# Attention products per head, new slots for the side work, and another order of the first loads in a fused mixer and feed-forward kernel

**Profiler page.** One profiled execution on the slowest core, in us unless ns is written; L12 is line 12 of the kernel. 1 busy time (PEld: TensorE's weight loads), 2 busy tenths in 40 slices (PEclk: granted clock), 3 DMA queues, 4 the chain that ended last, 5 costly groups with the idle time before them and its releaser, 6 DMA issues.

```text
span 1219.5 us, 18540 instructions
## 1 busy us (share of the span) xinstructions
PE 1195.0 (98%) x5968; PEld 630.9 (52%) x5968; DVE 987.7 (81%) x1981; ACT 671.4 (55%) x1395; POOL 307.6 (25%) x730
## 2 busy tenths in 40 slices
PE   7989999999999999999999999999999999999997
PEld 6878644455445554455445444454445444454443
DVE  7998999998999999996997779966996789845231
ACT  5863744677446753676346554565346545465242
POOL 0013312152123412052122413142213313132101
PEclk9999999999999999999999999999999999999999
DMA  6678410323112410313112210221120311010000
GB/s 223 221 201 170 156 36 9 140 94 98 35 54 104 156 45 10 104 53 104 35 36 87 96 35 16 99 69 53 35 99 23 104 27 35 27 52 1 1 35 35
DMA packets 51866, 91.81 MB, mean 75 GB/s; under 512 B 8896, under 2 KB 28608, under 8 KB 50880
## 3 DMA queue, kind: packets, MB, share of 16 engines
q1 hardware_dynamic: 50048, 86.01, 22.0%
q0 software_dynamic: 1728, 4.72, 2.2%
HBM read 65.99 MB, written 25.19 MB: 75 GB/s over the span
## 4 chain that ended last, share of the span: by engine, by line
PE 80%; DVE 7%; issue 4%; POOL 3%; ACT 3%; DMA 1%; SPq 0%; DVEq 0%; POOLq 0%; ACTq 0%
PE ps_up L638 13%; PE ps_up L637 13%; PE ps_gate L637 13%; PE ps_gate L638 13%; PE ps_down L656 11%; PE ps_down L655 11%; PE ps_y L598 2%; PE ps_x L580 2%; DVE h L1229 1%; DVE l L1229 1%; DVE hid L1229 1%; PE ps_x L559 1%; PE ps_down L806 1%; POOL rs L1158 1%; DMA q_scratch<-keys 1%
## 5 line engine op out<-in xcount | busy, mean ns | idle before, releaser
L655 PE MATMUL ps_down<-w,hid 128*128 128x512 f16 x768 | 291.3, 379 | 0.5 <-DVE hid L1612 0.3
L656 PE MATMUL ps_down<-w,hid 128*128 128x512 f16 x768 | 291.5, 380 | 0.0
L637 PE MATMUL ps_up<-x_hi,w 128*128 128x512 f16 x760 | 288.4, 379 | 0.3 <-DVE h_f L1625 0.3
L638 PE MATMUL ps_gate<-x_lo,w 128*128 128x512 f16 x760 | 288.5, 380 | 0.0
L638 PE MATMUL ps_up<-x_lo,w 128*128 128x512 f16 x760 | 288.5, 380 | 0.0
L637 PE MATMUL ps_gate<-x_hi,w 128*128 128x512 f16 x760 | 288.4, 380 | 0.0
L1102 ACT ACTIVATE h_f<-ps_gate 128x512 f32<-128x512 f32 x192 | 114.2, 595 | 262.0 <-PE ps_gate L638 260.4
L1625 DVE SCALAR_TENSOR_TENSOR h_f<-ps_up,h_f 128x512 f32<-128x512 f32 x192 | 132.1, 688 | 114.3 <-PE ps_up L638 105.3
L1094 ACT ACTIVATE hid<-h_f 128x512 f16<-128x512 f32 x192 | 119.7, 623 | 29.8 <-DVE h_f L1625 29.5
L1612 DVE TENSOR_TENSOR hid<-h_f,hid 128x512 f16<-128x512 f32 x192 | 131.0, 682 | 0.6 <-ACT hid L1094 0.3
L637 PEld LDWEIGHTS ps_up<-x_hi,w 128*128 128x128 f16 x760 | 74.2, 98 | 90.5 <-DVE h_f L1625 0.8
(11 more groups left out here) (247 smaller groups left out, 1768.1 us busy)
## 6 DMA issues: line engine op xcount, KB each, us to landing
xt<-x_tok SPq DMA_DIRECT2D x64, 256.0 KB, 2.7
out<-x SPq DMA_DIRECT2D x64, 256.0 KB, 2.1
xa<-x_chan SPq DMA_DIRECT2D x28, 515.0 KB, 7.3
xb<-x_chan SPq DMA_DIRECT2D x7, 2060.0 KB, 8.4
w<-weights POOLq DMA_DIRECT2D x12, 384.0 KB, 9.1
att<-den SPq DMA_DIRECT2D x32, 129.5 KB, 2.7
q_in<-q_scratch SPq DMA_DIRECT2D x7, 518.0 KB, 4.4
h_in<-h_scratch SPq DMA_DIRECT2D x7, 518.0 KB, 5.4
```

What stands on the lines that cost most here:

```text
L637: pe.matmul(ps_gu[k % 2][g][:, :], w, x1_hi[:, b, c, :], start=(c == 0), stop=False)
L638: mm = pe.matmul(ps_gu[k % 2][g][:, :], w, x1_lo[:, b, c, :], start=False, stop=(c == NC - 1))
L655: pe.matmul(ps_d[t % 2][:, :], h_hi[:, k, t * P:(t + 1) * P], w, start=(k == 0), stop=False)
L656: mm = pe.matmul(ps_d[t % 2][:, :], h_lo[:, k, t * P:(t + 1) * P], w, start=False, stop=(k == NH - 1))
```

**Starting point.**

| what | value |
|---|---|
| median of 3 runs | 1220.02 us (1219.98 to 1220.81) |
| profiled execution | 1221.28 us |
| its span in the trace | 1219.5 us |
| TensorE matmul (PE) busy | 1195.0 us, 98% |
| VectorE (DVE) busy | 987.7 us, 81% |
| ScalarE (ACT) busy | 671.4 us, 55% |
| GpSimd (POOL) busy | 307.6 us, 25% |
| granted TensorE clock, mean | 0.997 |

**Computes.**

```python
def mixer(x):                       # dwconv: 4 taps along the sequence, per channel
    low, highs = x, []
    for _ in range(2):              # analysis: two levels, each halves the sequence
        highs.append(dwconv(low, g_filter)[:, ::2])
        low = dwconv(low, h_filter)[:, ::2]
    h = low.reshape(B, N, 16, 32)   # linear attention on the low band
    q = k = elu(h) + 1
    kv = einsum('bnhd,bnhe->bhde', k, h)        # one 32x32 block per head
    z = k.sum(axis=1)
    low = einsum('bnhd,bhde->bnhe', q, kv) / (einsum('bnhd,bhd->bnh', q, z) + 1e-6)
    for h in reversed(highs):       # synthesis
        low = dwconv(repeat(low, 2), h_synth) + dwconv(repeat(h, 2), g_synth)
    return layer_norm(x + low) * gamma + beta

x = layernorm(x + mixer(x))
out = layernorm(x + ffn(x))         # silu(x @ wg.T) * (x @ wu.T) @ wd.T
```

**Modification.** It has three parts. The products of keys and values are made per head (32x32 blocks, stacked on 128 partitions, 128 columns for all four chunks) instead of per chunk (128x128); `kv_sum` shrinks from 512 to 128 columns, and the mask is laid over a broadcast of it. The pieces in `BESIDE` get other slots and another order, in the table as a whole; the pieces themselves are the same. And the first slice of x is loaded in the order of chunks 0, 3, 1, 2.

```diff
 BESIDE = {
-    (0, 0): [(NOW, "norm1", 4), (ANA, "low1", 0), (NOW, "xbeta", 4), (LATE, "keys", 0), (FIRST, "xb", 0)],
...
-    (0, 5): [(LATE, "kv", 0), (LATE, "kv_add", 0), (NOW, "normx", 4), (ANA, "low1_taps", (1, 2)), (NOW, "normq", 5)],
-    (0, 6): [(NOW, "norm1", 6), (NOW, "norm3", 4), (FIRST, "high1", 1), (FIRST, "high1_taps", (1, 1)),
-             (FIRST, "high1_taps", (1, 2)), (FIRST, "high1_taps", (1, 3))],
...
+    (0, 0): [(LATE, "keys", 0), (FIRST, "xb", 0), (NOW, "norm1", 4)],
...
+    (0, 5): [(LATE, "kv", 0), (ANA, "band2", 0), (NOW, "normq", 5), (LATE, "kv_add", 0), (NOW, "xbeta", 7),
+             (NOW, "norm3", 4), (LATE, "blocks", 0)],
+    (0, 6): [(NOW, "normx", 5), (NOW, "norm1", 6), (NOW, "norm1q", 6), (ANA, "low1_taps", (1, 2)),
+             (FIRST, "high1", 1), (FIRST, "high1_taps", (1, 1)), (FIRST, "high1_taps", (1, 2)),
+             (FIRST, "high1_taps", (1, 3))],
...
-        kv_sum = sb("kv_sum", [P, NC * P])
+        kv_sum = sb("kv_sum", [P, NC * HEAD])
...
-            for c in (3, 0, 1, 2):
+            for c in (0, 3, 1, 2):
                 sp.dma_start(xb[:, c, :], x_chan[:, 0, c, :]).then_inc(ld_x0[c], 16)
...
+            def kv_products(bank, turned_kv):
+
                 for c in range(NC):
                     for n in range(2):
-                        mm = pe.matmul(ps_x[:, c * P:(c + 1) * P], kvt[:, c, n * P:(n + 1) * P],
-                                       kvt[:, c, (2 + n) * P:(3 + n) * P], start=(n == 0), stop=(n == 1))
-                mm.then_inc(kv_ready, 1)
+                        for h in range(CHUNK_HEADS):
+                            at = h * HEAD
+                            mm = pe.matmul(bank[at:at + HEAD, c * HEAD:(c + 1) * HEAD],
+                                           turned_kv[:, c, n * P + at:n * P + at + HEAD],
+                                           turned_kv[:, c, (2 + n) * P + at:(2 + n) * P + at + HEAD],
+                                           start=(n == 0), stop=(n == 1))
+                return mm
+
+            def kv(a, batch, _):
+
+                pe.wait_ge(turn_out, NC * (a + 1))
+                kv_products(ps_x, kvt).then_inc(kv_ready, 1)
...
-                V.tensor_tensor(kv_sum[:, :], ps_x[:, :], kv_sum[:, :], ALU.add).then_inc(kv_added, 1)
+                V.tensor_tensor(kv_sum[:, :], ps_x[:, 0:NC * HEAD], kv_sum[:, :], ALU.add).then_inc(kv_added, 1)
...
-                V.tensor_tensor(kv_blocks[:, :, :], kv_sum[:, :].rearrange("p (c n) -> p c n", c=NC),
-                                mask[:, None, :].to_broadcast([P, NC, P]), ALU.mult).then_inc(blocks_step, 1)
+                V.tensor_tensor(kv_blocks[:, :, :].rearrange("p c (h n) -> p c h n", n=HEAD),
+                                kv_sum[:, :].rearrange("p (c n) -> p c n", c=NC)[:, :, None, :].to_broadcast(
+                                    [P, NC, CHUNK_HEADS, HEAD]),
+                                mask[:, None, :].to_broadcast([P, NC, P]).rearrange("p c (h n) -> p c h n", n=HEAD),
+                                ALU.mult).then_inc(blocks_step, 1)
```

More of the change, by code:

```diff
@@ L74 @@
-    (0, 4): [(LATE, "turn", 2), (ANA, "low1_taps", (1, 1)), (FIRST, "high1", 0), (FIRST, "high1_taps", (0, 1)),
-             (FIRST, "high1_taps", (0, 2)), (FIRST, "high1_taps", (0, 3)), (LATE, "turn", 3), (NOW, "norm2", 5)],
-    (0, 5): [(LATE, "kv", 0), (LATE, "kv_add", 0), (NOW, "normx", 4), (ANA, "low1_taps", (1, 2)), (NOW, "normq", 5)],
-    (0, 6): [(NOW, "norm1", 6), (NOW, "norm3", 4), (FIRST, "high1", 1), (FIRST, "high1_taps", (1, 1)),
-             (FIRST, "high1_taps", (1, 2)), (FIRST, "high1_taps", (1, 3))],
@@ new lines @@
+    (0, 1): [(NOW, "xbeta", 4), (NOW, "norm1q", 4), (NOW, "centre", 4), (ANA, "low1_taps", (0, 1)), (ANA, "low1", 0),
+             (NOW, "norm2", 4), (ANA, "low1_taps", (0, 2))],
+    (0, 2): [(NOW, "norm1", 5), (NOW, "normq", 4), (NOW, "norm1q", 5), (NOW, "centre", 5)],
+    (0, 3): [(NOW, "xbeta", 5), (ANA, "low1", 1), (ANA, "low1_taps", (0, 3)), (LATE, "turn", 0), (LATE, "turn", 1),
+             (NOW, "norm2", 5), (NOW, "xbeta", 6)],
+    (0, 4): [(NOW, "normx", 4), (LATE, "turn", 2), (ANA, "low1_taps", (1, 1)), (LATE, "turn", 3), (FIRST, "high1", 0),
+             (FIRST, "high1_taps", (0, 1)), (FIRST, "high1_taps", (0, 2)), (FIRST, "high1_taps", (0, 3))],
@@ new lines @@
+    (0, 5): [(LATE, "kv", 0), (ANA, "band2", 0), (NOW, "normq", 5), (LATE, "kv_add", 0), (NOW, "xbeta", 7),
[3 more added lines that the diff above has]
+             (FIRST, "high1_taps", (1, 3))],
+    (0, 7): [(NEXT, "synth1a", (0, 0)), (NOW, "norm1", 7), (NEXT, "synth1a", (0, 1)), (NOW, "norm3", 5),
+             (NEXT, "xbeta", 0)],
@@ new lines @@
+    (0, 8): [(NEXT, "synth2", 0), (ANA, "xa", 0), (NOW, "centre", 6), (ANA, "low1_taps", (1, 3))],
+    (0, 9): [(NOW, "norm1q", 7), (NEXT, "bands", 0), (NEXT, "synth2_high", 0), (ANA, "band2", 1),
+             (NEXT, "dens_add", 0)],
+    (0, 10): [(NEXT, "dens", 0), (NEXT, "xbeta", 1), (NEXT, "attend_kv", 0), (NOW, "norm2", 6)],
+    (0, 11): [(NEXT, "attend", 0), (NOW, "centre", 7)],
+    (0, 12): [(NOW, "z_mean", (0, 0)), (ANA, "xa", 1), (NEXT, "synth1a", (1, 0))],
+    (0, 12.5): [(NEXT, "synth2", 1)],
@@ new lines @@
+    (0, 13): [(NOW, "normq", 6), (NOW, "normx", 6), (NOW, "z_mean", (0, 1))],
+    (0, 13.5): [(NEXT, "synth2_low", 0), (NOW, "norm2", 7), (ANA, "band2", 2), (NEXT, "synth2_high", 1)],
+    (0, 14): [(NEXT, "synth1a", (1, 1)), (NOW, "square", (0, 0)), (NOW, "store", (0, 0)), (NOW, "norm3", 6)],
+    (0, 14.5): [(NEXT, "attend", 1), (NEXT, "synth1a", (2, 0)), (NOW, "square", (0, 1)), (NEXT, "attend_kv", 1),
+                (NEXT, "synth2_low", 1)],
+    (0, 15): [(NOW, "normq", 7), (NEXT, "attend_kv", 2), (NOW, "normx", 7), (NOW, "norm3", 7)],
@@ new lines @@
+    (0, 15.5): [(NEXT, "synth1b", (0, 0)), (NOW, "store", (0, 1)), (NOW, "store", (0, 2)), (NEXT, "synth1a", (2, 1))],
+    (0, 16): [(NEXT, "synth1b", (0, 1)), (NOW, "square", (0, 2)), (NEXT, "synth2", 2)],
+    (1, 0): [(NEXT, "synth1b", (1, 0)), (NOW, "store", (0, 3)), (NEXT, "synth2_high", 2), (NEXT, "synth1a", (3, 0))],
+    (1, 1): [(NEXT, "attend", 2), (NOW, "normalise", (0, 0)), (NEXT, "synth1b", (1, 1)), (NOW, "z_mean", (0, 2)),
+             (NOW, "z_scale", (0, 0))],
+    (1, 2): [(NEXT, "synth2", 3), (NOW, "z_scale", (0, 1)), (NEXT, "synth1a", (3, 1))],
@@ new lines @@
+    (1, 3): [(NEXT, "synth2_low", 2), (NEXT, "attend", 3)],
+    (1, 4): [(NOW, "square", (0, 3)), (NOW, "z_mean", (0, 3)), (NEXT, "synth1b", (2, 0)), (NOW, "normalise", (0, 1)),
+             (NEXT, "attend_kv", 3)],
+    (1, 5): [(NOW, "z_scale", (0, 2)), (NOW, "normalise", (0, 2)), (NEXT, "synth2_high", 3), (NEXT, "synth2_low", 3)],
+    (1, 6): [(NEXT, "synth1b", (2, 1)), (NOW, "z_scale", (0, 3))],
+    (1, 7): [(NEXT, "synth1b", (3, 0)), (NOW, "normalise", (0, 3)), (NEXT, "synth1b", (3, 1))],
@@ new lines @@
+    (1, 9): [(NEXT, "norm1", 0), (ANA, "band2_taps", (0, 0)), (ANA, "band2", 3), (NEXT, "norm1q", 0)],
+    (1, 10): [(AFTER, "xb", 0), (AFTER, "high1", 0), (NEXT, "xbeta", 2), (NEXT, "centre", 0), (NEXT, "norm1", 1),
+              (ANA, "band2_taps", (0, 1)), (NEXT, "norm2", 0)],
+    (1, 11): [(NEXT, "norm1q", 1), (NEXT, "norm1", 2), (AFTER, "high1_taps", (0, 1)), (NEXT, "normq", 0)],
+    (1, 12): [(NEXT, "centre", 1), (ANA, "band2_taps", (1, 0)), (NEXT, "norm2", 1), (NEXT, "norm1q", 2)],
+    (1, 12.5): [(ANA, "band2_taps", (1, 1)), (NEXT, "normx", 0), (AFTER, "high1", 1)],
@@ new lines @@
+    (1, 13): [(NEXT, "centre", 2), (NOW, "store", (1, 0)), (NEXT, "norm1", 3)],
+    (1, 13.5): [(NEXT, "normq", 1), (ANA, "band2_taps", (2, 0)), (NEXT, "norm1q", 3), (NEXT, "norm2", 2)],
+    (1, 14): [(NEXT, "xbeta", 3), (NEXT, "norm3", 0), (NEXT, "normq", 2), (NEXT, "centre", 3), (NEXT, "normx", 1),
+              (NOW, "z_mean", (1, 0)), (ANA, "band2_taps", (2, 1)), (NOW, "z_mean", (1, 1)), (NEXT, "norm2", 3),
+              (NOW, "z_scale", (1, 0))],
+    (1, 14.5): [(NEXT, "norm3", 1), (NOW, "store", (1, 1)), (NOW, "square", (1, 0)), (NEXT, "normx", 2),
+                (NEXT, "normq", 3), (AFTER, "high1_taps", (0, 2))],
@@ new lines @@
+    (1, 15): [(NEXT, "norm3", 2), (NEXT, "normx", 3), (NOW, "normalise", (1, 0)), (NOW, "z_mean", (1, 2)),
+              (NOW, "z_scale", (1, 1))],
+    (1, 15.5): [(NOW, "square", (1, 1)), (ANA, "band2_taps", (3, 0)), (ANA, "band2_taps", (3, 1)),
+                (NOW, "z_scale", (1, 2)), (NEXT, "norm3", 3), (NOW, "z_mean", (1, 3)), (AFTER, "high1_taps", (0, 3))],
+    (1, 16): [(NOW, "square", (1, 2)), (ANA, "exp", 0), (NOW, "normalise", (1, 1)), (NOW, "square", (1, 3)),
+              (NOW, "normalise", (1, 2)), (NOW, "store", (1, 2)), (AFTER, "high1_taps", (1, 1)),
+              (NOW, "store", (1, 3)), (NOW, "z_scale", (1, 3)), (AFTER, "high1_taps", (1, 2)),
+              (NOW, "normalise", (1, 3)), (AFTER, "high1_taps", (1, 3))],
@@ L530, in turn @@
                 mm.then_inc(turned, 1)
+            def kv_products(bank, turned_kv):
```

(20 more changed lines are left out.)

**Effect.** Change in run time: -0.17%.

| | before | changed |
|---|---|---|
| median | 1219.92 us (10 runs, 1217.93 to 1221.57) | 1217.88 us (10 runs, 1215.54 to 1218.66) |
| ratio | | 0.9983, 95% interval 0.9975 to 0.9991 |
| profiled execution | 1221.28 us | 1217.50 us |

What follows compares the result with a forecast made beforehand. TensorE was taken to bound the kernel from about 150 us, VectorE and ScalarE feeding the start before. Terms -1.0 - 1.2 - 1.0 + 1.4 - 1.5 = -3.3 us, about 2.3 counted on, gave 1217.7 us, between 1214.0 and 1222.0.

Steps and rivals of the forecast that it cites:

- the products: Products per head in the body: 1.0 to 1.9 us a set, likeliest 1.5, instead of 1.78; four sets save about 1 us.
- the slots: New places for the pieces beside TensorE's work in the body: may take back another 1 us of idle time.
- the order: Load order at the start: TensorE starts about 1.4 us later and ScalarE follows, costing 1.4 us.
- the wait behind the addition: Transpose waiting 1.24 us behind the products' addition: goes by the smaller addition and new slot, counted as 1.2 us saved.
- the prologue's additions: Four smaller additions at the start, of the same form as the body's, give back about 1.5 us.
- The rival: Small products paced by issue, 55 ns for each of 64 passes, 3.5 us a set: about 1225 us; slower given 0.17.

**Why the prediction was right, and which of its terms were not.**

The main cause: making the products per head frees TensorE for 1.0 us in each of four iterations, in the body (first gate product to last down product), where TensorE is idle for only 3.84 us. With that part alone the kernel was 3.84 us faster (ratio 0.9970, 0.9958 to 0.9982), and its body fell from 1084.93 to 1081.72 us. With everything changed the body was 1080.3 to 1080.4 us in each trace, 4.5 us less. The new slots alone took 1.06 us from the body and 1.73 us from the time; the load order alone added 1.68 us and left the body as it was. The prediction said 1217.7 us and 1217.88 was measured. Its signs for the products, the slots and the order were right. Its sizes were not, and that the sum came out so near is luck: the products gave 2 to 3 us more than it counted, and the slots, the wait behind the addition and the prologue's additions together over 2 us less.

- **The products were undersized.** I put a set of products at 1.5 us, likeliest, and so four sets at 1 us saved. A set took 0.69 us instead of 1.78, less than my lowest bound of 1.0; with the gap in front of it, it saved 1.00 us (2.00 to 1.00 us between its neighbours), and four saved about 4. The row that I had, the denominators' eight passes of 259 columns on four such groups within 0.65 us, has nearly the same 2072 columns as a set with its 2048, and so nearly the right time; I took the likeliest size from the middle of my range instead of from that row.
- **The rival did not come.** I feared that small passes are paced by their issue at 55 ns each, 3.5 us a set and 1225 us in all; no row gave the 55 ns. 64 passes in 0.69 us are 10.8 ns each. A rule in the Trainium skill, "TensorEngine Tiling (Array Packing)", section "Instruction Overhead", gives each matmul an overhead of about 60 cycles; if these added up, a set would take 1.6 us at 2.4 GHz, counted for its 64 passes, or 0.8 us, counted for the 32 matmuls of the source, which make two passes each (estimates from that page's figure). The trace's 0.69 us, at a granted clock of 1.00, is below both, so the overheads did not simply add up.
- **The wait of 1.24 us went, by the slot.** After the products TensorE had waited 1.24 us for VectorE to add them up. I said that this would go by the smaller addition and the new slot. With the products and additions alone changed, the wait grew to 1.80 us: VectorE came to the addition no sooner, since it stood behind a hidden-layer piece in the program; the addition ended 0.4 us sooner, and TensorE came 1.0 us sooner. With the slots alone changed the wait was gone, though the addition was the old one.
- **The slots.** I counted 1.2 us for this wait and 1.0 us beside it. The slots alone took 1.06 us from the body, and 1.33 us beyond what the products alone gave (1081.72 to 1080.39 us). New waits came, of 1.0 us for the hidden layer (0.3 before) and 0.6 us of an up product for VectorE; that I had named as a chance and not priced. TensorE's idle time in the body fell by 0.57 us only (3.84 to 3.27), and where the other half microsecond comes from stays open.
- **The prologue's additions gave nothing that could be measured.** I counted 1.5 us for four additions that are 0.4 us shorter each. Changed alone, the prologue gave 0.21 us, ratio 0.9996 (0.9987 to 1.0005); 1.5 us lies just inside this interval. The step that failed, as far as this shows, is counting the whole shortening as time saved. Two of the four additions did stand on the chain of work that ended last in the trace before, for 0.60 us each; with them shorter, VectorE waited 0.24 and 1.64 us for ScalarE in the same places, and the chain ran through stores of the keys instead, 6.8 to 7.1 us each.
- **The load order costs about what I said, when it stands alone**: 1.4 us predicted, 1.68 measured (ratio 1.0017, 1.0008 to 1.0026). TensorE's first convolution started at 7.94 instead of 6.33 us. In the changed kernel its cost is not settled: the new order was 2.04, 4.64 and 3.91 us faster than the kernel before in three measurements, the old order 4.70 and 3.17, and side by side the two did not differ (ratios 0.9967 and 0.9968). The intervals of the first two, one kernel measured twice (0.9975 to 0.9991 and 0.9948 to 0.9976), hardly touch, so measurements seem to scatter by more than an interval says.
- **Why 2.04 us and not 4.5.** The body's 4.5 us is the same in every trace with the whole change in the body, but the first gate product came anywhere between 125.36 and 129.98 us over all kernels. One and the same kernel, the changed one with the old order, had it at 125.36 us in one trace and at 128.16 in another. By this sum a front that is some 2.5 us longer is what remains; how much of it the load order makes, and how much is scatter, was not shown.

I had taken 1.0 us off my sum of -3.3 us with the reason that not all of VectorE's savings are on the path. That reason fits what the prologue showed.

**What to carry to other kernels.**

Where the result of a matmul is used only in diagonal blocks of 32, compute the blocks alone, each on its own group of 32 output partitions: the work on TensorE fell from 1.78 to 0.69 us although there are four times as many instructions, and in a stretch that TensorE bounds most of the saving arrived, 3.21 of 4.0 us. A shorter operation on an engine that has other work ahead of it takes no more off a wait than its own shortening (0.4 us here); moving the operation ended the wait. That an operation stands on the critical chain does not make its shortening a gain: the next chain may be right behind. When changes are near the scatter of the whole, cut the span at an event and compare the pieces: here the body agreed within 0.1 us for the same code, while the front varied by some microseconds.

**What the runs showed of the hardware.**

The instructions of the products in the body of the changed kernel (durations in ns: min/median/max), weight loads and matmuls:

```profile
L534 PEld LDWEIGHTS ps_x<-kvt_mem x256: 106/109/114, 152.9 to 566.4; 128*32 128x32 f32 x128
L534 PE MATMUL ps_x<-kvt_mem x256: 195/196/218, 152.9 to 566.4; 128*32 128x32 f32 x128
```

A pass has a weight load of 109 ns and a matmul of 196 ns in the records, and still 64 of each pass within 0.69 us, one every 10.8 ns, over four groups, so both overlap. The first small matmul began 0.31 us behind the start of the product ahead of it, where one big product follows the other after 0.22 us: about 0.1 us more ahead of a set of small ones. The Trainium skill, "TensorEngine Tiling (Array Packing)", section "Key Properties", says that a change of the tiling mode drains the engine; the gap of 0.1 us agrees with that, but no run here isolates it. VectorE's addition out of PSUM fell from 0.68 to 0.28 us for a quarter of the columns.
